# Queries' softmax of the mixer formed on ScalarE beside the projections, its output bias folded into a matrix, and the edge scatters dealt anew

## The diff under test

In `mix0` the queries' softmax moves. During the projections ScalarE copies the query columns scaled by -SCALE, VectorE takes the minimum of each head from that copy (which is minus the scaled maximum), and ScalarE, two tiles behind, forms eight exponentials a tile (one for each head, 128x32) with scale -1 and that minimum as bias; each leaves its sum in `qs` through `accum_out`. The key columns are a second copy. ScalarE copies the values of even tiles, VectorE those of odd tiles, each under a semaphore of its own. During the maxima VectorE takes the reciprocals of all sums in one instruction (128x200). The 25 divisions (`share`) stand at new places on VectorE: 12 in the key loop, one behind every second subtraction, 2 after `CN`, 3 after `CT`, and 8 at the head of the first passes of the queries' loop. That loop keeps the two transposes, ScalarE's eviction, the product with `M`, the addition and the statistics. The output bias is no longer added to the residual: an eighth of it (`BO`) is added to every row of `M`, since each head's query softmax sums to one and there are eight heads. `CM` and `CMB` become parts of `M`. TensorE waits for `M` before its first product, no longer before the first transposes.

The counts of scatters change: in the layers of `mix0` 32, 140, 150, 66; then 45, 162, 9 and 18, 41; in `experts` what is left (137) is spread over all 64 tiles.

```diff
-BESIDE = (32, 158, 156, 80)
+BESIDE = (32, 140, 150, 66)
...
-NODES = 156
+NODES = 162
...
-self.place_pairs(pool, 44)
+self.place_pairs(pool, 45)
...
-self.place_pairs(pool, 12)
+self.place_pairs(pool, 18)
...
-CM, cmT, dg, CMB = sb("CM", [P, D]), sb("cmT", [P, 2]), sb("dg", [P, 2, P]), sb("CMB", [P, D])
+cmT, dg = sb("cmT", [P, 2]), sb("dg", [P, 2, P])
 KD, EK = sb("KD", [P, 2, D]), sb("EK", [P, 2, D])
 rd, CN, CT, M = sb("rd", [P, 2]), sb("CN", [P, 2, P]), sb("CT", [P, 2, P]), sb("M", [P, 2, D])
-qm, qs = sb("qm", [P, 2, MH]), sb("qs", [P, 2, MH])
-QD, QE = KD, EK
+CM, CMB, BO = M[:, 0, :], M[:, 1, :], sb("BO", [P, D])
+qm, qs = sb("qm", [P, NT, MH]), sb("qs", [P, NT, MH])
...
+dve.tensor_scalar(BO[:, :], brow[:, 0, :], 1.0 / MH, None, ALU.mult)
...
-dve.wait_ge(s("mm"), t + 1)
-dve.tensor_copy(VX[:, at(t), :, 0:P], pv[r % 2].rearrange("p (c n) -> p c n", c=2)).then_inc(s("v"), 1)
-rows = slice(0, TAIL if isinstance(t, int) and t == NT - 1 else P)
+if t % 2:
+    dve.wait_ge(s("mm"), t + 1)
+    dve.tensor_copy(VX[:, t, :, 0:P], pv[1].rearrange("p (c n) -> p c n", c=2)).then_inc(s("v1"), 1)
+dve.wait_ge(s("qk"), t + 1)
+dve.tensor_reduce(qm[:, t, :], mh(QK[:, t, 0:D]), AX.X, ALU.min).then_inc(s("qm"), 1)
+rows = slice(0, TAIL if t == NT - 1 else P)
 need(dve, s("cm"), t)
-dve.wait_ge(s("qk"), t + 1)
-dve.tensor_tensor(CM[rows, :], CM[rows, :], QK[rows, at(t), D:], ALU.max).then_inc(s("cm"), 1)
-dve.tensor_tensor(H[:, at(t), :], H[:, at(t), :], brow[:, 0, :].unsqueeze(1), ALU.add)
...
+dve.wait_ge(s("qe"), NT)
+dve.reciprocal(qs[:, :, :], qs[:, :, :])
...
+def share(first, end):
+    for t in range(first, min(end, NT)):
+        q = mh(QK[:, t, 0:D])
+        dve.tensor_tensor(q, q, qs[:, t, :].unsqueeze(2).to_broadcast([P, MH, MD]), ALU.mult).then_inc(s("qr"), 1)
...
+share(t // 2, t // 2 + 1)
...
+share(12, 14)
 dve.wait_ge(s("ctt"), 1)
 dve.tensor_copy(CT[:, :, :], pt[0]).then_inc(s("ct"), 1)
+share(14, 17)
 dve.wait_ge(s("m"), 1)
-dve.tensor_copy(M[:, :, :], banks[2][:, :].rearrange("p (c n) -> p c n", c=2)).then_inc(s("ms"), 1)
+dve.tensor_tensor(M[:, :, :], banks[2][:, :].rearrange("p (c n) -> p c n", c=2), BO[:, :].unsqueeze(1).to_broadcast([P, 2, D]), ALU.add).then_inc(s("ms"), 1)
 def step(i, u):
+    t = i * NU + u
+    share(17 + t, 18 + t)
     on, t, r = tile(i, u, 1, NU, NT)
-    if on:
-        b = r % 2
-        dve.wait_ge(s("qe"), t + 1)
-        dve.tensor_reduce(qs[:, b, :], mh(QE[:, b, :]), AX.X, ALU.add)
-    on0, t0, r0 = tile(i, u, 0, NU, NT)
-    if on0:
-        b0 = r0 % 2
-        need(dve, s("qe"), t0 - 1)
-        dve.tensor_reduce(qm[:, b0, :], mh(QK[:, at(t0), 0:D].squeeze(1)), AX.X, ALU.max)
-    dve.drain()
-    if on:
-        dve.reciprocal(qs[:, b, :], qs[:, b, :])
-    if on0:
-        dve.tensor_tensor(mh(QD[:, b0, :]), mh(QK[:, at(t0), 0:D].squeeze(1)), qm[:, b0, :].unsqueeze(2).to_broadcast([P, MH, MD]), ALU.subtract).then_inc(s("qd"), 1)
-    dve.drain()
-    if on:
-        dve.tensor_tensor(mh(QE[:, b, :]), mh(QE[:, b, :]), qs[:, b, :].unsqueeze(2).to_broadcast([P, MH, MD]), ALU.mult).then_inc(s("qr"), 1)
-    on, t, r = tile(i, u, 3, NU, NT)
     if on:
         dve.wait_ge(s("y"), t + 1)
         dve.tensor_tensor(H[:, at(t), :], H[:, at(t), :], py[r % 2], ALU.add).then_inc(s("h"), 1)
         dve.drain()
         dve.bn_stats(st[:, at(t), :], H[:, at(t), :])
-steps(dve, NT, NU, 3, step)
+steps(dve, NT, NU, 1, step)
...
+    on, t, r = tile(i, u, 2, NU, NT)
+    if on:
+        act.wait_ge(s("qm"), t + 1)
+        for h in range(MH):
+            q = QK[:, t, h * MD:(h + 1) * MD]
+            last = act.activation(q, q, ACT.Exp, scale=-1.0, bias=qm[:, t, h:h + 1], accum_out=qs[:, t, h:h + 1])
+        last.then_inc(s("qe"), 1)
     on, t, r = tile(i, u, 1, NU, NT)
     if on:
         act.wait_ge(s("mm"), t + 1)
-        act.activation(QK[:, at(t), :], pqk[r % 2][:, :], ACT.Copy).then_inc(s("qk"), 1)
-steps(act, NT, NU, 1, step)
+        act.activation(QK[:, t, 0:D], pqk[t % 2][:, 0:D], ACT.Copy, scale=-SCALE)
+        act.activation(QK[:, t, D:], pqk[t % 2][:, D:], ACT.Copy).then_inc(s("qk"), 1)
+        if t % 2 == 0:
+            act.activation(VX[:, t, :, 0:P], pv[0].rearrange("p (c n) -> p c n", c=2), ACT.Copy).then_inc(s("v0"), 1)
+steps(act, NT, NU, 2, step)
...
-        act.wait_ge(s("qd"), t + 1)
-        need(act, s("qtr"), t - 1)
-        act.activation(QE[:, r % 2, :], QD[:, r % 2, :], ACT.Exp, scale=SCALE).then_inc(s("qe"), 1)
-    on, t, r = tile(i, u, 2, NU, NT)
-    if on:
         act.wait_ge(s("qtr"), t + 1)
         need(act, s("y"), t - 1)
         act.activation(rowT[:, r % 2, :, :], pt[r % 2], ACT.Copy).then_inc(s("qt"), 1)
-steps(act, NT, NU, 2, step)
+steps(act, NT, NU, 0, step)
...
-pe.wait_ge(s("ms"), 1)
 def step(i, u):
-    on, t, r = tile(i, u, 1, NU, NT)
+    on, t, r = tile(i, u, 0, NU, NT)
     if on:
         b = r % 2
         pe.wait_ge(s("qr"), t + 1)
         need(pe, s("qt"), t - 1)
-        pe.transpose(pt[b][:, 0, :], QE[:, b, 0:P], self.identf[:, :])
-        pe.transpose(pt[b][:, 1, :], QE[:, b, P:], self.identf[:, :]).then_inc(s("qtr"), 1)
-    on, t, r = tile(i, u, 2, NU, NT)
+        pe.transpose(pt[b][:, 0, :], QK[:, t, 0:P], self.identf[:, :])
+        pe.transpose(pt[b][:, 1, :], QK[:, t, P:D], self.identf[:, :]).then_inc(s("qtr"), 1)
+    on, t, r = tile(i, u, 1, NU, NT)
     if on:
         b = r % 2
+        if t == 0:
+            pe.wait_ge(s("ms"), 1)
...
-self.place_pairs(pool, 38)
+self.place_pairs(pool, 41)
...
+LEFT = EC - self.placed
...
-self.place_pairs(pool, 128 * (t + 1) // XT - 128 * t // XT)
+self.place_pairs(pool, LEFT * (t + 1) // XT - LEFT * t // XT)
```

More of the change, by code:

```diff
@@ L1517, in mix0 @@
         n = self.sem
-        names = ("wf", "st", "sd", "row", "tr", "tt", "mm", "qk", "v", "cm", "cmt", "dg", "cmb", "kd", "ek", "cx", "cn", "ct", "ctt", "m", "ms",
-                 "qd", "qe", "qr", "qtr", "qt", "y", "h", "st2", "sd2", "frow", "ftr", "ftt", "u", "gel", "fy", "fh",
+        names = ("wf", "st", "sd", "row", "tr", "tt", "mm", "qk", "v0", "v1", "cm", "cmt", "dg", "cmb", "kd", "ek", "cx", "cn", "ct", "ctt", "m", "ms",
+                 "qm", "qe", "qr", "qtr", "qt", "y", "h", "st2", "sd2", "frow", "ftr", "ftt", "u", "gel", "fy", "fh",
                  "c0", "c1", "dE", "dP", "dV")
@@ L1669, in step @@
                             if on:
-                                dve.wait_ge(s("mm"), t + 1)
-                                dve.tensor_copy(VX[:, at(t), :, 0:P], pv[r % 2].rearrange("p (c n) -> p c n", c=2)).then_inc(s("v"), 1)
-                                rows = slice(0, TAIL if isinstance(t, int) and t == NT - 1 else P)
+                                if t % 2:
[4 more added lines that the diff above has]
+                                rows = slice(0, TAIL if t == NT - 1 else P)
                                 need(dve, s("cm"), t)
-                                dve.wait_ge(s("qk"), t + 1)
-                                dve.tensor_tensor(CM[rows, :], CM[rows, :], QK[rows, at(t), D:], ALU.max).then_inc(s("cm"), 1)
-                                dve.tensor_tensor(H[:, at(t), :], H[:, at(t), :], brow[:, 0, :].unsqueeze(1), ALU.add)
+                                dve.tensor_tensor(CM[rows, :], CM[rows, :], QK[rows, t, D:], ALU.max).then_inc(s("cm"), 1)
                                 if t in front:
@@ L1859, in step @@
                                 need(pe, s("qk"), t - 1)
-                                need(pe, s("v"), t - 1)
+                                need(pe, s(f"v{t % 2}"), t // 2)
                                 for ch in range(2):
@@ L1879, in step @@
                             if on:
+                                if t == 0:
+                                    pe.wait_ge(s("v0"), (NT + 1) // 2)
+                                    pe.wait_ge(s("v1"), NT // 2)
                                 pe.wait_ge(s("ek"), t + 1)
@@ L1913, in step @@
                                 last.then_inc(s("y"), 1)
-                        steps(pe, NT, NU, 2, step)
+                        steps(pe, NT, NU, 1, step)
                         if layer == LAYERS - 1:
```

## What the kernel has to compute

```python
def _linear_attn(x, Wq, Wk, Wv, Wo, bo):
    b, n, dm = x.shape
    split = lambda t: t.reshape(b, n, HEADS, DH).transpose(0, 2, 1, 3)   # HEADS 8, DH 32
    scale = DH ** (-0.25)
    q = jax.nn.softmax(split(x @ Wq) * scale, axis=-1)    # over the 32 of a head
    k = jax.nn.softmax(split(x @ Wk) * scale, axis=-2)    # over all tokens
    v = split(x @ Wv)
    context = jnp.einsum('bhnd,bhne->bhde', k, v)
    out = jnp.einsum('bhnd,bhde->bhne', q, context)
    out = out.transpose(0, 2, 1, 3).reshape(b, n, dm)
    return out @ Wo + bo

def _forward(x, ...):
    for i in range(DEPTH):                                 # DEPTH 4
        h = _layernorm(x, ln1_g[i], ln1_b[i])
        x = x + _linear_attn(h, Wq[i], Wk[i], Wv[i], Wo[i], bo[i])
        h = _layernorm(x, ln2_g[i], ln2_b[i])
        x = x + (gelu(h @ W1[i] + b1[i]) @ W2[i] + b2[i])
    return x
```

## The kernel as it stood

| what | value |
|---|---|
| device time, median of 3 runs | 5472.8 us (5459.92, 5472.8, 5474.56) |
| span of the profiled execution | 5466.2 us |
| busy, share of the span | PE 81%, PEld 59%, DVE 63%, ACT 36%, POOL 57% |
| mean granted TensorE clock | 0.899 of full speed |
| layers of `mix0` begin at | 144, 577, 1011 and 1423 us |
| layer 2: projections | 1021 to 1104 us |
| layer 2: maxima and keys | 1104 to 1127 us |
| layer 2: combined matrix | 1127 to 1132 us |
| layer 2: queries | 1132 to 1199 us |
| layer 2: feed-forward | 1201 to 1420 us |
| scatters (L669) | 800, 1671.9 us busy on POOL |

### Its profile

How to read it: one execution, slowest core, us unless ns; L and a number is a source line. 1 busy time by engine, 2 the same in 40 slices (tenths; PEclk the granted TensorE clock), 3 DMA queues, 4 the chain that set the end, 5 groups by cost and what they waited for, 6 DMA issues and landing times. The chain is left out here.

```text
span 5466.2 us, 68774 instructions
## 1 busy us (share of the span) xinstructions
PE 4441.3 (81%) x20103; PEld 3234.6 (59%) x20103; DVE 3446.3 (63%) x6836; ACT 1954.9 (36%) x6195; POOL 3138.7 (57%) x2019
## 2 busy tenths in 40 slices
PE   6779679879866878788886887499848999998988
PEld 4557457657644666666665664355526777775455
DVE  7686576776667888888887787511165444443355
ACT  2332233333221656656665786122211221111122
POOL 2023588788788777777776887788443444440000
PEclk9999889989978888888888998599969999999999
DMA  9999623322324888888862444399835555552010
GB/s 301 303 345 335 167 33 41 60 35 39 71 17 105 248 248 246 246 239 241 239 200 66 72 96 115 75 268 297 252 126 188 203 204 193 199 197 68 0 29 24
DMA packets 767010, 878.82 MB, mean 161 GB/s; under 512 B 387191, under 2 KB 630168, under 8 KB 763364
## 3 DMA queue, kind: packets, MB, share of 16 engines
q1 hardware_dynamic: 334890, 620.50, 34.0%
q0 software_dynamic: 412656, 238.08, 21.0%
q10 hardware_dynamic: 19146, 16.44, 1.0%
HBM read 676.64 MB, written 226.45 MB: 165 GB/s over the span
## 5 line engine op out<-in xcount | busy, mean ns | idle before, releaser
L669 POOL DMA_INDIRECT pairs<-REC,FARC x800 | 1671.9, 2090 | 584.2 <-issue 226.4
L1034 PE MATMUL a_pa<-a_VW,identf 128*128 128x260 f32 x1792 | 576.2, 477 | 246.6 <-issue 154.7
L925 POOL DMA_INDIRECT a_KV<-kv_tab,KEYS x560 | 576.4, 1029 | 173.2 <-issue 159.5
L1034 PEld LDWEIGHTS a_pa<-a_VW,identf 128*128 128x128 f32 x1792 | 403.3, 236 | 331.8 <-issue 175.8
L2555 DVE TENSOR_TENSOR AIN<-AIN,w_pin 128x512 f32<-128x512 f32 (+1 forms) x325 | 216.4, 666 | 392.7 <-PE w_pin L2594 386.6
L997 ACT ACTIVATE a_VW<-a_KV,a_VW 128x64 f32<-128x64 f32 x1680 | 410.2, 334 | 2.7
L925 POOL DMA_INDIRECT XN<-kv_tab,KEYS x336 | 346.3, 1031 | 102.4 <-issue 92.4
L2489 POOL TENSOR_TENSOR RES<-RES,REC 128x1600 f32<-128x1600 f32 x52 | 185.3, 3582 | 252.5 <-DMA REC<-pairs 252.3
L2602 PE MATMUL w_pout<-FIO,w_tT 128*128 128x256 f32 x1250 | 321.3, 381 | 9.3 <-ACT w_tT L2570 9.3
L2570 ACT ACTIVATE w_tT<-w_pt 128x256 f32<-128x256 f32 (+1 forms) x325 | 118.7, 373 | 539.3 <-PE w_pt L2590 539.3
L2489 POOL TENSOR_TENSOR HB<-HB,REC 128x1600 f32<-128x1600 f32 x48 | 171.1, 3583 | 236.1 <-DMA REC<-pairs 236.0
(11 more groups left out here) (635 smaller groups left out, 10188.6 us busy)
## 6 DMA issues: line engine op xcount, KB each, us to landing
pairs<-ZERO SPq DMA_DIRECT2D x32, 5000.0 KB, 44.8
e_W<-in_L_ffn_w SPq DMA_DIRECT2D x192, 512.0 KB, 6.3
REC<-pairs SPq DMA_DIRECT2D x100, 800.0 KB, 8.3
RES<-pairs SPq DMA_DIRECT2D x13, 3200.0 KB, 10.2
HB<-pairs SPq DMA_DIRECT2D x12, 3200.0 KB, 10.5
m_crow<-cell_tab SPq DMA_DIRECT2D x73, 488.3 KB
row_tab<-a_arow SPq DMA_DIRECT2D x224, 130.0 KB, 3.9
n_AR<-row_tab SPq DMA_DIRECT2D x28, 1040.0 KB, 5.4
```

Of the source, the lines that this page charges most:

```text
L669: pool.indirect_dma_start(self.pairs[half], bass.IndirectOffsetOnAxis(self.FARC[:, i:i + 1].bitcast(I32), 0), self.REC[:, i, 0:4].bitcast( ...
L925: pool.indirect_dma_start(KV[t % UB][:, j, :], None, self.kv_tab, bass.IndirectOffsetOnAxis(self.SIDX[:, t * ROW + j:t * ROW + j + 1], 0), ...
L1034: last = pe.matmul(sums[t % NA], self.identf[:, :], VW[:, t % NV, e, :, :], start=e == 0, stop=e == ROW - 1)
```

## A guess before measuring

No engine was full throughout: TensorE paced projections and feed-forward, VectorE the queries, the zero fill ended layer 0. mix0 -58.3 and later stages +28 gave -30.3 on 5472.8: 5442 us, range 5400 to 5500.

## On the chip

The kernel now needs 0.74% less time.

The changed kernel takes 5431.4 us (median; 5430.1 to 5433.2) against 5471.3 for the kernel before on the same chip: ratio 0.9926, 95% interval 0.9914 to 0.9938, 40 us faster. 5442 was forecast.

What follows compares the result with a forecast made beforehand.

Steps and rivals of the forecast that it cites:

- Projections: mix0 projections, layers 1 to 3: ScalarE becomes the bound at 3.8 us a tile; with the table load +14 us a layer.
- rival (b): Projections: fetching the accumulator costs a whole activation, 244 ns, a layer 32 us worse; +65, 5538 us; chance 0.14.
- (e)'s hidden fetch: Projections: accumulator fetch hidden, ScalarE keeps up with TensorE; -32 us a layer, sum -63, 5410 us; chance 0.17.
- Queries: mix0 queries' phase: from 67 us to 33, a gain of 34 us a layer.
- rival (c): Queries: TensorE stays at 1.2 GHz, gain 10 us instead of 34; +42, 5515 us; chance 0.1.
- Maxima, keys and `M`: mix0, layers 1 to 3: maxima stay covered, key loop +1 us, gap before the combined matrix +0.5 us.
- Layer 0: mix0's first layer: the edits are worth nothing, since the zero fill ends it.
- GpSimd in layer 2: End of mix0's layer 2: with 150 scatters GpSimd could end some 25 us sooner, so it does not yet bound.
- my four signs of being wrong: Fetch above 0.13 us, queries' clock near 0.5, VectorE's reductions holding ScalarE up, or GpSimd ending layer 2.
- The later stages: Stages behind mix0: the 38 scatters dealt there exceed most of GpSimd's idle time and cost +28 us in all.
- Rival (d): Later stages: the dealt scatters hide after all, 0 to +8 us there; 5415 to 5423 us; chance 0.14.
- Experts: Experts' stage: the last gather comes 48 us later, 33 of it hidden; +14 us.

Runs made afterwards that it cites:

- sum_on_vector: Changed kernel with the heads' sums by one VectorE reduction a tile instead of the exponentials' accumulators; 5414.0 us, ratio 0.9910 to the kernel before.
- softmax_alone: Changed kernel with the scatter counts of the kernel before; 5461.1 us, ratio 0.9988 to the kernel before.
- deal_alone: Kernel before with only the new counts of scatters, softmax as before; 5493.2 us, ratio 1.0048 to the kernel before.
- even_spread_alone: Kernel before with the 115 scatters left for experts spread evenly over its 64 tiles; 5471.0 us against 5502.4, ratio 0.9947.
- other_deal: Changed kernel with scatters dealt 36, 149, 150, 67 in the layers and 133 in experts; 5412.2 us, ratio 0.9899 to the kernel before.

## Review

### Why the prediction was right, point by point

- **Projections: right.** +14 a layer forecast, +12.5 to +15.5 measured. The fetch, the disputed price, is 0.09 us against 0.083 taken from VectorE's row; rival (b), at 0.244, is out, and so is (e)'s hidden fetch. sum_on_vector shows the dependence on it. The Trainium skill (ScalarE: Activation LUTs, What ACT_TABLE_LOAD costs) gives an activation with a pointer bias about 280 ns + 0.833 ns a column, and neighbours that overlap by 93 ns: as an estimate 0.21 us for 32 columns, which agrees with the 0.21 of the timeline and the 0.23 of sum_on_vector.
- **Queries: right in mechanism, small by 6.** -34 forecast, -36 in layer 0 and -40 or -41 in the others. The term was 28 us of tiles with 5 for fill, drain and tiles at the lower clock; the phase took 28 in all, at a granted clock of 1.00, the 2.4 GHz level. The gate did not stay low, so rival (c) is out. By the Trainium skill (TensorE: Matmul & The Clock Gate, Part 1) the clock rises with activity; the trace agrees, 0.76 with TensorE waiting and 1.00 with it full.
- **Maxima, keys and `M`: right within 3 us.** +1.5 forecast, between -1.5 and +2.4 measured.
- **Layer 0: right.** Its 19 us (36 less 16.5 in the projections) are lost beside the fill.
- **GpSimd in layer 2: wrong, and hidden by luck.** I let it end that layer 25 us sooner, "so it does not yet bound there"; that it would end layer 2 was one of my four signs of being wrong, and it came. The misreading is the 11.1 us of idle, most of which I took as room: 7.5 are left when GpSimd comes last. Room is 6 x 2.56 + 11.1 - 7.5 = 19 us, and the layer gained 18.2. That this meets the forecast of 18.5 is luck: the queries gave 6 more, GpSimd held some 4 back. softmax_alone shows that the deal is what makes room for any gain.
- **The later stages: +28 forecast, +33 measured.** att_out 10.3 (8.5), route 7.4 (5), project 3.3 (0.5; 1.2 to 1.4 in four further kernels with the same 45). In att_out it is the same misreading: I took 1.7 of the idle 7.72 for the meeting, 4.4 are left, and six scatters at 2.31, 13.9, less 3.3 make 10.6. In route 4.3 of the 5.51 are left. Rival (d), that the scatters hide, is refuted by deal_alone.
- **Experts: right, with one thing unseen.** +14 forecast, +9.8 measured. From its first gather on the stage issued its last one 42 us later (361.6 to 403.5; 48 forecast), and the transposes ended 7 us behind it where they had ended 39 behind, so 32 were hidden (33 forecast). What I did not see is that the old order itself cost time: even_spread_alone shows that spreading by itself returns 29 us, and the 22 scatters more cost 39 (391.3 to 430.4), 1.8 each; together they make the 9.8.

The medians came out 10 us better than forecast (5431.4 against 5442). The traces differ by 38 us, 8 more than the 30 forecast: queries 6 or 7 a layer in three layers (+19), less 5 in the later stages, 4 in layer 2 and 6 in layer 0, which I had at nothing and which is not shown to belong to the change; the other 4 are small terms of the layers.

### What to carry to other kernels

When a background queue (here 800 scatters on GpSimd, 2.3 to 2.6 us each) is dealt over stages that end in a meeting, it can bound as soon as the work in front gets faster: here a gain there counted only with the room that was found elsewhere for the queue. Look for that room in the idle rows of the queue's engine at each meeting, past the stage that first comes to mind; here batch_norm, which nobody had given any, took 20 for 4.4 us. Subtract from such an idle time what is left of it where the queue itself ends a stage (here 4.3 to 7.5 us). And where such a queue shares an engine's list with loads that another engine needs, spread it evenly before counting its items.

### What the runs showed of the hardware

The accumulator of a ScalarE activation is read by an instruction of its own, which shows 271 ns beside its neighbours and costs about 0.09 us (0.30 us from one exponential of 128x32 to the next with it, 1.81/8 = 0.23 without). An indirect scatter of this kernel keeps GpSimd busy for 2.0 us and comes every 2.3 us where nothing holds it; beside the zero fill, with a DMA share of 1.07 (other_deal, 500 to 555 us), a pair of them comes only every 13 to 15 us. The same gathers of att_rows took 1009 to 1011 ns in nine kernels and 998 in three (medians), for a reason that stays open.
